# Four graph layers on one core: who applies the inner norm in the second layer's node stage, and in which order

**Profile.** How to read it: one execution, slowest core, us unless ns; L and a number is a source line. 1 busy time by engine, 2 the same in 40 slices (tenths; PEclk the granted TensorE clock), 3 DMA queues, 4 the chain that set the end, 5 groups by cost and what they waited for, 6 DMA issues and landing times. The chain is left out here.

```text
span 6922.6 us, 98220 instructions
## 1 busy us (share of the span) xinstructions
PE 4727.9 (68%) x18452; PEld 3498.5 (51%) x18453; DVE 4130.7 (60%) x9730; ACT 2926.6 (42%) x8245; POOL 4144.1 (60%) x3730
## 2 busy tenths in 40 slices
PE   7366666660566666687777777775567777777799
PEld 5244443340333333476666666664455555555688
DVE  4366666677445445584444444445589899888554
ACT  0133333335233333252222222222288888888543
POOL 1566666641666666426888888882367777777110
PEclk9566667675667777797777777777788889888899
DMA  6334444424555555416888888886556666666110
GB/s 201 105 105 108 107 111 107 107 71 150 167 176 177 173 180 176 121 64 119 132 132 131 130 133 132 131 129 186 180 158 182 181 183 190 180 177 181 41 34 28
DMA packets 704339, 947.55 MB, mean 137 GB/s; under 512 B 99439, under 2 KB 560847, under 8 KB 704176
## 3 DMA queue, kind: packets, MB, share of 16 engines
q0 software_dynamic: 277808, 587.53, 37.3%
q1 hardware_dynamic: 406928, 338.53, 17.1%
q10 hardware_dynamic: 19440, 19.79, 0.8%
HBM read 756.06 MB, written 189.40 MB: 137 GB/s over the span
## 5 line engine op out<-in xcount | busy, mean ns | idle before, releaser
L1727 POOL DMA_INDIRECT gcn<-c_update,c_target x832 | 1301.4, 1564 | 271.3 <-issue 231.5
L664 POOL DMA_INDIRECT e_rows<-hrow,e_idx x832 | 814.8, 979 | 491.2 <-issue 239.7
L2093 POOL DMA_INDIRECT s_rows<-kv,s_idx x832 | 798.1, 959 | 384.4 <-issue 221.6
L1202 POOL DMA_INDIRECT g_rows<-x,g_idx x784 | 778.4, 993 | 393.0 <-issue 235.1
L727 PE MATMUL psum<-e_rows,e_onehot 128*128 128x265 f32 x1664 | 671.5, 559 | 307.3 <-DVE acc L821 133.8
L1321 PE MATMUL psum<-g_rows,g_onehot 128*128 x1664 | 611.3, 531 | 213.9 <-ACT g_rows L1225 167.9
L2196 PE MATMUL psum<-queries_sums,s_spread 128*128 x1664 | 514.7, 463 | 260.6 <-issue 157.6
L727 PEld LDWEIGHTS psum<-e_rows,e_onehot 128*128 128x128 f32 x1664 | 401.2, 266 | 517.9 <-issue 212.9
L1321 PEld LDWEIGHTS psum<-g_rows,g_onehot 128*128 128x128 f32 x1664 | 421.4, 266 | 420.5 <-issue 345.0
L1663 PE MATMUL psum<-c_same,c_onehot 128*128 128x128 f32 x1664 | 348.5, 375 | 397.6 <-issue 202.5
L1283 DVE TENSOR_TENSOR acc<-acc,psum 128x1024 f32 x208 | 253.5, 1219 | 599.8 <-remote 339.7
(11 more groups left out here) (368 smaller groups left out, 9402.8 us busy)
## 6 DMA issues: line engine op xcount, KB each, us to landing
g_attr<-in_edge_attr SPq DMA_DIRECT2D x196, 512.0 KB
c_srow<-rows_src SPq DMA_DIRECT2D x208, 256.0 KB
e_drow<-rows_dloc SPq DMA_DIRECT2D x208, 128.0 KB
c_feat<-in_edge_feat SPq DMA_DIRECT2D x832, 32.0 KB
s_drow<-rows_dloc SPq DMA_DIRECT2D x208, 128.0 KB
n_sums<-gcn SPq DMA_DIRECT2D x100, 256.0 KB
e_rows<-hrow,e_idx POOLq DMA_INDIRECT x832
edge_rows<-c_edge_rows SPq DMA_DIRECT2D x208, 64.0 KB
```

What stands on the lines that cost most here:

```text
L664: pool.indirect_dma_start(rows[u][:, s, 0:D + H], None, k.hrow, bass.IndirectOffsetOnAxis(ap=idx[u][:, s:s + 1], axis=0)).then_inc(gathere ...
L1202: pool.indirect_dma_start(rows[:, s, :], None, k.x1, bass.IndirectOffsetOnAxis(ap=idx[:, s:s + 1], axis=0)).then_inc(gathered[n % ROUND], 16)
L1727: pool.indirect_dma_start(k.gcn[a], bass.IndirectOffsetOnAxis(ap=target[q][:, a:a + 1], axis=0), update[q][:, a, :], None, compute_op=ALU. ...
L2093: pool.indirect_dma_start(rows[at.u][:, st, 0:2 * D], None, k.kv, bass.IndirectOffsetOnAxis(ap=idx[at.u][:, st:st + 1], axis=0)).then_inc( ...
```

**Old kernel.**

| what | us |
|---|---|
| median of 3 runs (lowest, highest) | 6924.19 (6922.42, 6930.59) |
| profiled execution, its own time | 6924.24 |
| its span in the trace | 6922.6 |
| TensorE busy over the span | 4727.9 (68%) |
| VectorE busy over the span | 4130.7 (60%) |
| ScalarE busy over the span | 2926.6 (42%) |
| first z transpose to last output transpose of this stage | 2933.8 to 3131.2 |

**Reference program.**

```
z = x + aggr
h = relu(z @ W1 + b1) @ W2 + b2
y = layernorm(x + relu(h), gamma, beta)     # the inner norm
x = layernorm(x + y)                        # the outer norm, no gamma or beta
support = x @ W                             # next layer
```

**Patch.** ScalarE gets a new task, norm_inner, that computes `y*std + shift` per row. VectorE's inner_norm is split in two: inner_scale makes the reciprocal and the shift column, inner_affine multiplies by gamma, adds beta and x and takes the statistics. On both engines the order of the list is another one. TensorE's and GpSimd's lists stay.

```diff
-            staged([(4, norm_out), (5, keep_support), (0, copy_z), (1, hide), (4, copy_out), (3, root),
-                    (2, root_inner)])(act)
+            def norm_inner(it, b):
+                act.wait_ge(inner_scaled, it * PAIRS + b + 1)
+                norm_rows(act, y[b], y[b], std[b], shift[b]).then_inc(inner_ready, 1)
+
+            staged([(3, norm_inner), (5, keep_support), (0, copy_z), (1, hide), (4, norm_out), (4, copy_out),
+                    (2, root_inner), (3, root)])(act)
...
-            def inner_norm(it, b):
-                m = it * PAIRS + b
-                ch = Chain(dve, norm_chain, m * 8)
+            def inner_scale(it, b):
+                m = it * PAIRS + b
+                ch = Chain(dve, scale_chain, m * 2)
                 dve.wait_ge(inner_std, m + 1)
-                norm_apply(dve, ch, y[b], y[b], mean_var[b], std[b])
+                norm_scale(dve, ch, mean_var[b], std[b], shift[b])
+                dve.sem_inc(inner_scaled, 1)
+                assert ch.n == 2
+
+            def inner_affine(it, b):
+                m = it * PAIRS + b
+                ch = Chain(dve, norm_chain, m * 5)
+                dve.wait_ge(inner_ready, m + 1)
                 ch.then(dve.tensor_tensor(y[b][:], y[b][:], over_tiles(rows3[:, 1, :]), ALU.mult))
...
-            staged([(4, out_scale), (3, inner_norm), (2, residual)])(dve)
+            staged([(3, inner_scale), (2, residual), (4, out_scale), (3, inner_affine)])(dve)
```

More of the change, by code:

```diff
@@ L1366, in gin_nodes @@
              "support_ready"))
-        beta_added = sem("n2_beta_added")
-        setup, outer_chain, inner_chain, norm_chain = (
-            sem(f"n2_{n}") for n in ("setup", "outer_chain", "inner_chain", "norm_chain"))
+        beta_added, inner_scaled, inner_ready = (
+            sem(f"n2_{n}") for n in ("beta_added", "inner_scaled", "inner_ready"))
+        setup, outer_chain, inner_chain, norm_chain, scale_chain = (
+            sem(f"n2_{n}") for n in ("setup", "outer_chain", "inner_chain", "norm_chain", "scale_chain"))
         block = ctx.enter_context(nc.Block())
@@ L1528, in inner_norm @@
                 norm_stats(dve, ch, y[b], stats[b], mean_var[b], var_ready)
-                assert ch.n == 8
+                assert ch.n == 5
             def out_scale(it, b):
```

**Forecast.** VectorE was taken to set the stage's pace, with TensorE nearly full. The longer cycle's 27.5 us, less 2 us for the drain, plus a few for the clock, gave +28 us: 6952 us, range 6941 to 6976.

**Effect.** Slower: a run takes 0.73% more time than it did.

| | us |
|---|---|
| before, median (10 runs beside the changed kernel) | 6919.82 (6902.58 to 6933.78) |
| changed, median (10 runs) | 6970.39 (6956.39 to 6979.48) |
| ratio, 95% interval | 1.0073 (1.006 to 1.0086) |
| profiled execution before, after: span | 6922.6, 6961.9 |

The account below looks back on a forecast made before the run.

Parts of the forecast that it names:

- Direction and mechanism: Each turn TensorE stands still between mix and output transpose, for hide and outer norm; slower by over 0.2%, chance 0.90.
- Base turn of 7.25 us: Stage before the change: 25 output transposes begin over 174.0 us, 7.25 us a turn, with VectorE setting the pace.
- The new cycle: Projection to mix's end, hide, outer norm, transposes, handovers: 8.5 us a turn against 7.25, 27.5 us over 22 turns.
- The granted clock, "may add a few": On TensorE, idle a quarter of each turn, a slipping granted clock may add a few us.
- The drain: End of the stage, paced by VectorE before: may give back 2 us.
- The other side: Wait behind hide mostly hidden, TensorE's 6.3 us paces: 24 turns save 22 us, 6902 us; faster by over 0.2%: 0.05.

**Why the prediction was right, and where it was mis-sized.**

The main cause of the slowdown: ScalarE's outer norm was put behind hide, hide needs TensorE's mix of the same turn, and the output transpose needs the outer norm, so TensorE stands still for 1.9 us in each turn, and after most of these waits its granted clock falls. The kernel before with nothing but this one task moved behind hide was 0.69% slower (ratio 1.0069, interval 1.0047 to 1.0091), against 0.73% for the whole change, with the same turns of 8.18 and 9.87 us.

- **Direction and mechanism: right.** The forecast followed each engine's list and found the closed chain mix, hide, outer norm, output transpose. The trace after shows the wait, 38.0 us over 20 turns, which is all of TensorE's idle time in them.
- **Base turn of 7.25 us, paced by VectorE: right as a mean.** It hid that most turns before take some 6.8 us and four of the first 20 take 8 to 11 us, those in which TensorE waits for VectorE, for 1.8 to 2.9 us. The first 20 distances between output transposes sum to 148.9 us, 7.44 each; the last four to 24.4.
- **The new cycle, forecast 8.5 us: 8.18 measured, of which TensorE is busy 6.28 and idle 1.90.** Hide and outer norm overlap by 0.11 us at the handover, the next projection starts 0.49 us after the transposes begin, not 0.60, and the other links are some hundredths shorter each. The cycle was forecast to cost 27.5 us. Over the first 20 distances TensorE's idle time grew by 19.0 us, from 19.0 to 38.0: the kernel before had waited too, for VectorE and for hide.
- **The granted clock, "may add a few": the step that was mis-sized.** Fourteen of 20 turns took 9.87 us, each 1.69 us more than the other six, 23.7 us in all. The kernel before had two turns of this kind, so against it TensorE was busy 19.3 us longer for the same matmuls, 149.17 in place of 129.89 us: as much as the wait cost. With the wait filled with four matmuls a turn that no output needs, the first distance was still 9.87 us; from the second on the clock stayed at 1.00 and the turns took 8.17 to 8.19 us. The output transposes came over 190.1 us in place of 215.1, and the kernel was 0.23% slower than before (interval 0.12 to 0.34%) in place of 0.73%.
- **The drain, forecast to give back 2 us: it cost 3.** Its last four distances sum to 27.5 us, against 24.4; with the wait filled they sum to 24.5. The start of the stage, for which nothing was forecast, grew by 3.7 us (first z transpose to first output transpose 27.14 us, 23.48 before). It didn't grow with the order alone moved (23.52), and by 1.0 us with the whole change but the outer norm first again (24.52). What it hangs on was not followed further.
- **The other side, a gain of 22 us if TensorE paced the turn: not reached.** The 6.3 us were TensorE's busy time. Even the undisturbed turns before took 6.82 us, because project waits 0.49 us for hide in them. With the outer norm and its scale back at the head of their lists and the work still moved, the kernel was 0.15% slower than before (interval 0.04 to 0.27%), not faster.

Adding up the stage in the traces: more idle time 19.0 us, more busy time by the clock 19.3 us, drain 3.1 us, start 3.7 us, together 45.1 us, against 44.8 measured from first z transpose to last output transpose. The timed median moved by 50.6 us. The 6 us between are smaller than the scatter of single runs and were not traced.

The forecast of +28 us was 23 us short of the 50.6. That the time forecast, 6952 us, with its range of 6941 to 6976, still held the 6970.39 is in part luck. The cycle was put 8.5 us too high, and that made up for part of a clock, a drain and a start that were put some 26 us too low (taking 2.5 us for the clock, which the sum of +28 leaves for it).

**What to carry to other kernels.**

Before a task is moved within an in-order queue, write down what it waits for from the other engines in the same turn: a producer that is placed behind a task that waits for its own consumer's engine closes a loop, and its length is the sum of all that stands on it, however idle the engines are. And price a wait on TensorE twice, once as idle time and once as the matmuls behind it at 1.2 GHz; here each added 19 us. And set it against the waits that were there before: the new one took the place of 19.0 us of others. VectorE's busy share fell by over a quarter in the slower kernel, so a relieved engine is no sign of a gain.

**What the runs showed of the hardware.**

- In the changed kernel TensorE waited once in each full turn, 3.67 us before the first and 1.90 us before each of the others. Behind the first wait and 13 of the next 19 came a turn of 9.86 or 9.87 us (in the one traced in pieces the granted clock fell to 0.50), behind the other six one of 8.18 us. In the kernel before, two of four waits for VectorE, the one of 2.91 us and one of 2.60 us, were followed by such a loss; the one of 1.81 us and another of 2.60 us were not. In the kernel with the whole change but the outer norm and its scale first again, waits of 1.3 to 1.8 us, one in each turn of 7.6 to 8.1 us, left the clock at 1.00 (window below). With the wait of the changed kernel filled by 1.7 us of matmuls it was 1.00 from the second turn on. The Trainium skill, "TensorE: Matmul & The Clock Gate", "Why this matters for your kernels", advises to let no long gaps stand between bursts of matmuls; here waits of 1.90 us had the effect too.

```profile
2930.00:3085.00 155.00, 125.66 (x636) 106.71 (x637) 125.25 (x321) 94.14 (x220) 46.83 (x40) 1.00 0.20 68
```

- VectorE and GpSimd held each other up. In the kernel with the outer norm first again, the addition of two SBUF tiles on VectorE had a median of 1.64 us where it fell beside GpSimd's addition, and 0.69 us in the changed kernel, where it did not; GpSimd's own went from 1.28 to 1.61 us. The medians of these two, from the trace of the kernel with the outer norm first again (ns min/median/max, first and last start):

```profile
L1539 DVE TENSOR_TENSOR n_y<-n_y,n_x x25: 691/1640/1644, 2925.6 to 3109.8; 128x512 f32<-128x512 f32 x25
```
```profile
L1393 POOL TENSOR_TENSOR n_x<-n_x,n_rows x25: 1264/1610/1621, 2920.0 to 3102.8; 128x512 f32<-128x512 f32 x25
```

  In the changed kernel GpSimd's addition met a tiny instruction instead, and the shift column of 128x2 took 0.97 us there, and 0.16 us elsewhere. The Trainium skill, "SBUF — State Buffer", "SBUF: two separate sides", has it that a VectorE instruction with two SBUF inputs and a GpSimd instruction that reads SBUF exclude each other for the whole instruction. The trace agrees: in the turn shown here the two additions overlap from 3049.22 to 3050.31, and VectorE's ended 0.55 us after GpSimd's, not far from its own length of 0.69 us.

```profile
3048.70 1.61 POOL L1393 TENSOR_TENSOR n_x<-n_x,n_rows 128x512 f32<-128x512 f32 x1 [0.98 <-DVE n_mv L946]
```
```profile
3049.22 1.64 DVE L1539 TENSOR_TENSOR n_y<-n_y,n_x 128x512 f32<-128x512 f32 x1
```
